# Moving the evictions of four finished context banks, and the first layer-norm blocks, to other slots of VectorE's program

## What was changed

In slots counted within a quad, the four copies of the quad before stood at slots 63 (of the quad itself), 0, 3 and 4; they now stand at 63, 0, 1 and 3. The copies into ctxn stay at 2, 4, 6 and 8. The account of VectorE's load in `own_tiles` is changed to match. The front blocks of the next batches (`front_at`: layer norm, transposes, values, z) start at slots 1, 96 and 191 of batch 0, where they started at 7, 101 and 195.

```diff
@@ own_tiles
-            ahead += 7 - beside[n] - (7 if i in (63, 0, 3) else 11 if i == 4 else 4 if i in (2, 6, 8) else 0)
+            ahead += 7 - beside[n] - (7 if i in (63, 0, 1, 3) else 4 if i in (2, 4, 6, 8) else 0)
@@ front_at
-    return 7 + 94 * (f - 1) + 9 * blk
+    return 1 + 95 * (f - 1) + 9 * blk
@@ vector_program
                     if q < 15 and n % 64 == 63:
                         vector_quad_copy(q, 0)
-                    elif q and n % 64 in (0, 3, 4):
-                        vector_quad_copy(q - 1, (0, 3, 4).index(n % 64) + 1)
+                    elif q and n % 64 in (0, 1, 3):
+                        vector_quad_copy(q - 1, (n % 64 + 3) // 2)
```

## The computation

```python
x = x + _layernorm(_L0_attn_ref(_layernorm(x, axis=-1), ...), axis=-1)
x = x + _layernorm(_L0_ffn_ref(_layernorm(x, axis=-1), ...), axis=-1)
# _L0_attn_ref: k, q and v projections; one scalar z per token and head from k and q
# out_i = sum_j max(0, 1 - |z_i - z_j|/b_h) * v_j,   by head, divided by T
```

## The kernel as it stood

| | |
|---|---|
| median of 3 runs | 2271.18 us (2269.71 to 2276.34) |
| profiled execution, its own time | 2276.34 us |
| its span | 2274.9 us |
| TensorE busy | 2001.5 us (88%) |
| VectorE busy | 1949.5 us (86%) |
| ScalarE busy | 1929.9 us (85%) |
| GpSimd busy | 965.9 us (42%) |
| distance tiles by ScalarE (L1139) | 932, mean 2022 ns |
| their second half on VectorE (L1466) | 932, mean 1219 ns |
| tiles wholly by VectorE (L1488 and L1464) | 92, means 2351 and 1351 ns |
| product on TensorE (L931) | 8192 instructions, 1085.8 us busy |

### Its profile

How to read it: one execution, slowest core, us unless ns; L and a number is a source line. 1 busy time by engine, 2 the same in 40 slices (tenths; PEclk the granted TensorE clock), 3 DMA queues, 4 the chain that set the end, 5 groups by cost and what they waited for, 6 DMA issues and landing times.

```text
span 2274.9 us, 30762 instructions
## 1 busy us (share of the span) xinstructions
PE 2001.5 (88%) x11838; PEld 736.9 (32%) x11838; DVE 1949.5 (86%) x2792; ACT 1929.9 (85%) x1284; POOL 965.9 (42%) x412
## 2 busy tenths in 40 slices
PE   6789989888989999986799999778999999899957
PEld 4323233232322222221222232212223224677733
DVE  4698999798999999999999999999999997654418
ACT  3699999999999999999999999999999996122214
POOL 1100110010308538443185486322774674377747
PEclk9999999999999989999999999989999999999988
DMA  6415333524431202131212030312120304699888
GB/s 237 169 61 191 112 134 135 183 75 149 153 114 32 88 21 89 45 119 56 93 33 86 21 113 23 125 56 84 33 86 22 107 3 124 166 241 240 215 222 303
DMA packets 184535, 259.27 MB, mean 114 GB/s; under 512 B 22728, under 2 KB 162632, under 8 KB 176200
## 3 DMA queue, kind: packets, MB, share of 16 engines
q1 hardware_dynamic: 169904, 237.84, 31.1%
q0 software_dynamic: 12288, 18.88, 4.4%
q10 hardware_dynamic: 2200, 0.60, 0.1%
HBM read 187.25 MB, written 70.03 MB: 113 GB/s over the span
## 4 chain that ended last, share of the span: by engine, by line
ACT 30%; PE 28%; DVE 21%; POOL 9%; issue 6%; DMA 5%; SPq 0%; DVEq 0%; POOLq 0%; ACTq 0%
ACT TB L1139 29%; PE ps L931 11%; DVE TB L1466 10%; PE ps L841 5%; POOL scr L1647 4%; PE ps L878 3%; DVE TB L1488 3%; PE ps L886 2%; DMA TB<-h_rows,ZB 2%; DVE st L1198 1%; DMA y_rows<-ZB 1%; PE ps L862 1%; PE ps L1040 1%; PE ps L1017 1%; DVE TB L1464 1%
## 5 line engine op out<-in xcount | busy, mean ns | idle before, releaser
L1139 ACT ACTIVATE TB<-ZB,nzk 128x2048 f32<-128x2048 f32 x932 | 1776.6, 2022 | 59.2 <-DMA ZB<-zq_rows 49.7
L931 PE MATMUL ps<-TB,V 128*32 128x512 f32 x8192 | 1085.8, 623 | 192.4 <-DVE TB L1466 160.9
L1466 DVE TENSOR_SCALAR TB<-TB 128x2048 f32<-128x2048 f32 x932 | 1109.8, 1219 | 40.2 <-ACT TB L1139 39.0
L1647 POOL TENSOR_TENSOR scr<-ebase,scr 128x256 f32<-128x256 f32 x12 | 507.0, 42253 | 0.0
L931 PEld LDWEIGHTS ps<-TB,V 128*32 128x32 f32 x8192 | 186.3, 110 | 837.7 <-DVE TB L1466 515.6
L878 PE MATMUL ps<-XF,wsgu 128*128 128x512 f32 x512 | 277.5, 635 | 0.0
L1617 POOL TENSOR_SCALAR ve<-mv 128x4 f32<-128x4 f32 x44 | 49.5, 1125 | 521.9 <-DVE mv L1202 521.6
L1488 DVE SCALAR_TENSOR_TENSOR TB<-ZB,kz 128x2048 f32<-128x2048 f32 x92 | 216.3, 2351 | 0.1
L1645 POOL TENSOR_TENSOR scr<-ebase,scr 128x4 f32<-128x4 f32 x12 | 48.5, 4038 | 355.7 <-DVE scr L1332 355.7
L1171 ACT ACTIVATE ZB<-ps 128x128 f32<-128x128 f32 x64 | 17.8, 278 | 168.0 <-PE ps L1017 95.4
L878 PEld LDWEIGHTS ps<-XF,wsgu 128*128 128x128 f32 x512 | 81.5, 189 | 172.3 <-issue 168.6
(11 more groups left out here) (196 smaller groups left out, 1704.4 us busy)
## 6 DMA issues: line engine op xcount, KB each, us to landing
ZB<-zq_rows SPq DMA_DIRECT2D x64, 1024.0 KB, 6.9
scr<-fused_w SPq DMA_DIRECT2D x32, 512.0 KB, 3.8
TB<-y_rows SPq DMA_DIRECT2D x24, 512.0 KB, 8.0
TB<-in_egu_w SPq DMA_DIRECT2D x44, 256.0 KB
y_rows<-zero SPq DMA_DIRECT2D x20, 512.0 KB, 4.8
fused_w<-TB SPq DMA_DIRECT2D x4, 2048.0 KB, 13.7
scr<-fused_w SPq DMA_DIRECT2D x32, 256.0 KB, 2.6
XF<-in_x SPq DMA_DIRECT2D x24, 256.0 KB, 7.6
```

Source lines behind the costliest of these rows:

```text
L931: ins = pe.matmul(ps[k][32 * c:32 * c + 32, :], V[:, o:o + 32], tile(n)[:, 512 * c:512 * c + 512], start=(kb == 0), stop=(kb == KB - 1))
L1139: act.activation(tile(e), zrow(head), ACT.Abs, bias=nzk[b][:, kb * H + g:kb * H + g + 1], scale=1.0).then_inc(s_abs, 1)
L1466: dve.tensor_scalar(T, T, 1.0, 1.0, ALU.min, ALU.subtract).then_inc(s_bump, 1)
L1647: pool.tensor_tensor(E4[:, :, 0:64], view(ebase[:, 0:1], 0, [[0, 4], [0, 64]]), E4[:, :, 0:64], ALU.pow).then_inc(s_ex, 1)
```

## A guess before measuring

The prediction took ScalarE to bound the 1024 steps, with gains reaching the end only where it waits, in batch 0. Its sum was 2271.2 - 4.5 = 2266.7 us, range 2256 to 2276.

## Measured

Run time went up by 0.52%.

| | before | after |
|---|---|---|
| median, four runs each | 2273.11 us (2269.71 to 2276.34) | 2287.97 us (2286.45 to 2288.71) |
| ratio after/before | | 1.0052, 95% interval 1.0034 to 1.0070 |
| span of the profiled execution | 2274.9 us | 2289.9 us |
| ScalarE busy | 1929.9 us | 1930.7 us |
| VectorE busy | 1949.5 us | 1949.5 us |

What follows compares the result with a forecast made beforehand.

Steps and rivals of the forecast that it cites:

- ScalarE bounds the steps: Over the 1024 steps ScalarE is the limit: busy 300.00 of 300.00 us in a stretch of batch 2.
- TensorE is the fuller engine in batch 0: In batch 0 front work makes TensorE fuller, ScalarE busy 59.99 of 65.00 us; only there can gains reach the end.
- TensorE no longer stands for the copies: At the restarts of the copied banks, most of TensorE's 21.2 us in 16 waits for VectorE's copies should go.
- the strongest way to the other side: Early input wait at slot 1, fourth copy waiting 15 times for a transpose: about 2281 us; slower by over 0.3%: 0.15.
- half of ScalarE's 9.5 us wait for a free tile would go: ScalarE's waits for TensorE to free a tile, placed in batch 0, shrink by about 4.5 us.
- the number of wholly-made tiles stays: Tiles VectorE makes wholly stay at 92; each one more or less is worth up to 2.0 us of ScalarE.
- The front block that asks for its input too early: At slot 1 VectorE waits for an input only just asked for; part of the slower case of about 2281 us.

## Afterwards

### Why the prediction was wrong: the wait was turned round, and the tiles moved

**The measured outcome and its cause.** The kernel became 0.52% slower (0.34 to 0.70), where 0.2% faster was forecast, and its 2287.97 us lie outside the range of 2256 to 2276. The main cause is the pair of earlier copies: with the third and fourth copy of a finished bank moved to slots 1 and 3 (of the 64 steps of a quad), and the front blocks (the layer norms and projections of the next batches) and all tiles in their old places, the kernel was 0.50% slower (0.34 to 0.66). The second cause is the layout of the tiles that VectorE makes wholly, which the moved front blocks shifted: that layout alone made it 0.20% slower (0.07 to 0.32). The two do not add up. With the copies put back and all else changed, the kernel was 0.21% slower (0.08 to 0.34); with the tiles put back and all else changed, also 0.21% (0.07 to 0.35). Each undoing thus returns some 0.3% of the recorded 0.52%. Against the nine further executions of the changed kernel (median 2282.92 us, no chip on record) it returns 0.1% or less (medians of 2280.76 and 2281.37 us), which is inside their scatter; how much of the whole change's loss belongs to each part is not settled.

**That ScalarE bounds the steps: right.** It made the same 932 tiles (1776.6 us busy before, 1779.9 after), and 11.1 us of the 15.0 us between the two spans are its own lateness at the last tile. That TensorE is the fuller engine in batch 0 was misread: in the stretch of 65.00 us shown for it, TensorE was busy for 57.42 us and ScalarE for 59.99.

**That TensorE no longer stands for the copies: right, and the wrong thing to count.** TensorE's 21.2 us before VectorE's copies fell to nothing (5.2 us of them had stood at the third bank's restart, 16.0 us at the fourth's). But the third copy writes into the first of only two cT buffers, and that one is free when TensorE has transposed it, which TensorE does between the last step of the quad and the first of the next. At slot 3 that was always done. At slot 1 VectorE is at the next quad's second step, and TensorE, when late, is not there. The fourth copy stands to the second transpose in the same way, and that transpose waits for VectorE's own copy at slot 2. So the wait changed sides: VectorE, which had not waited for a transpose at these two copies at all, stood for 24.6 us in 20 waits (7.5 us in 6 at the third, 17.1 us in 14 at the fourth); with the copies alone moved, 25.2 us in 22. On TensorE's side nothing was won: with the copies alone moved it waited 184.3 us for VectorE's tiles and copies, against 185.2 us before. After the whole change it was 201.3 us (199.6 + 1.7 for wholly-made tiles), but 11.9 us of that are one stand behind VectorE's wait for an input. The prediction named the wait for a transpose, for the fourth copy, as the strongest way to the other side, with about 2281 us, and left it out of the sum; it did not see it for the third.

**That half of ScalarE's 9.5 us wait for a free tile would go: the term that failed.** It was the whole gain in the sum. That wait was 11.1 us after the change, and 10.8 us with the copies alone. Nothing tied it to the copies: its 16 waits in the kernel before stood at steps 91 to 101, 177 to 185, 206 and 275, and quads start at steps 64, 128, 192 and 256. The one that the prediction cites, 2.23 us, was at step 206, 14 steps behind the boundary, and the stand of TensorE ahead of it, 2.71 us, was for a tile and not for a copy. Nor did all of ScalarE's waits stand in batch 0: of the 7.0 us for the rows of z, which a DMA brings for each next head, 3.7 us stood in batches 1 and 2. After the change this wait rose from 7.0 to 11.8 us, and ScalarE's wait for the shared expert's matmul from 2.2 to 5.5 us.

**One queue, one order.** All three engines went through their programs strictly in order, so a copy that waits holds up each tile behind it: at the boundary of step 896 three waits (3.11, 2.12 and 1.21 us) ended in a stand of TensorE of 3.62 us and one of ScalarE of 5.52 us. The Trainium skill, "PSUM — Partial Sum Buffer", section "Engine vs sequencer instructions", says of ScalarE, VectorE and GpSimd that their queues are strictly first in, first out, and that matmuls start and complete in program order; the traces here agree, with no later tile overtaking a waiting copy.

**That the number of wholly-made tiles stays, and so costs nothing: the number was right, the conclusion wrong.** It is 92 in both. But the front shift in batch 0 laid them out anew in all batches, since the account runs on, and that layout alone, in the kernel before, costs 0.20%. In its trace ScalarE was 7.1 us later at the last tile, and 5.2 us of that are its waits for the rows of z (7.0 us before, 12.2 us with the new layout; at steps 66 and 67 together 3.4 and 7.6 us). The tile that stands close behind the copies at step 896 is not the reason by itself: with the new layout alone ScalarE stood there for 0.29 us, and for 5.52 us only with the early copies as well. This is read from one execution of each kernel, while executions of the kernel before spread from 2269.41 to 2283.62 us; no run switched the loads' place apart from the layout.

**The front block that asks for its input too early: it happened, and cost nothing that shows.** VectorE stood for 11.0 us at slot 1 of batch 0 for the input of the next batch. With the new layout alone the kernel was 0.20% slower, with the new layout and the moved front blocks 0.21%. With eight tile buffers ScalarE could run on meanwhile: 60 tiles in a row took 113.72 us right through that wait, as in the kernel before.

**What stays open.** The two copies are not a sum of two: the third alone 0.01% (-0.14 to 0.17), the fourth alone 0.12% (-0.02 to 0.25), both 0.50%. One account would be that only the pair leaves VectorE no room between two stands. VectorE's waits at the copies and behind the transposes were 37.1 us before the change (17.2 + 19.9), 29.6 us with the third moved (9.4 + 7.6 + 12.6), 41.1 us with the fourth (13.5 + 15.1 + 12.5) and 50.3 us with both (19.7 + 25.2 + 5.4). But the sums do not bear it out in two kernels: with both copies and the front blocks moved and the old layout they are 46.0 us (14.4 + 26.0 + 5.6) and the loss only 0.21%, and after the whole change they are 38.7 us (10.6 + 24.6 + 3.5), near the 37.1 us of the kernel before, and the loss is 0.52%. So that the turned wait comes with the two early copies is shown, and that they cost the time is shown; how the one makes the other is argued from single boundaries. Why the moved front blocks should help the early copies when the layout is the old one was not found. The 4.2 us that the profiled execution lost in the tail have no cause in the change that is known.

### What to carry to other kernels

A copy out of a bank has two ends: before it is moved earlier to let its source go, look at what frees its destination: the wait may only change sides, to the engine that every later tile must pass. Where a placement is made by a running account, one small shift at the start moves it everywhere; compare the layouts before and after, tile by tile, and switch the two effects apart before either is priced. Counting a stall that goes away says nothing of the time until the stall that takes its place is counted too, and until it is seen that the waits of the engine that bounds the stretch stand where that stall stood.

### What the runs showed of the hardware

A stand of TensorE of 3.62 us was followed by a step at half the clock: the 8 matmuls took 1.94 us, against 1.06 us a few us before the stand, and the granted clock read 0.50 from 1695 to 1698 us and 1.00 in the 12 us to 1692 us, that is 1.2 GHz and 2.4 GHz. So this stall, which started on VectorE, cost TensorE 0.9 us more than its length in the first step behind it. The Trainium skill, "TensorE: Matmul & The Clock Gate", section "What's actually happening", says that the throttled state is the default and activity releases it; this trace agrees, with 0.50 behind the stand and 0.96 again between 1700 and 1706 us.
